# A fused attention and feed-forward layer: wo's rows centred on chip, the second norm's row turned ahead of a branch, one strided mask product per bank

## The chip, the cores and the metric

The kernel runs on 8 cores of one Trainium2 chip. Each core holds the whole program and computes its own 128 of the 1024 rows (every eighth row of the sequence); no core talks to another. The time of an execution is that of its slowest core, in device microseconds. TensorE (PE) does matrix products and transposes, ScalarE (ACT) and VectorE (DVE) read and write SBUF and PSUM, GpSimd (POOL) only SBUF; SyncE (SP) issues loads. The engines run their own streams of instructions and meet at semaphores.

## The reference

One decoder layer with normalisation both before and behind each half, in float32; the feed-forward weights are integers with scales:

```python
x = x + _layernorm(_L0_attn_ref(_layernorm(x), Wq, Wk, Wv, Wo))   # (1, 1024, 512), 32 heads of 16, 8 key groups, causal, rope
x = x + _layernorm(_L0_ffn_ref(_layernorm(x), gate_wq, gate_scale, up_wq, up_scale, down_wq, down_scale))

def _layernorm(x, axis=-1, eps=1e-05):
    return (x - mean(x)) / sqrt(var(x) + eps)
# attention ends with: out @ Wo.T
# feed-forward: h = silu(gate) * up;  h @ (down_wq * down_scale).T, hidden width 1792
```

## The kernel before

**Precision.** Products run on a fast float32 form. An operand is therefore split into a high part (a cast) and a low part (the rest, by a subtraction), and a product is high*high + high*low + low*high. The weights `wo_raw` (four pieces of 128 x 512) are split by GpSimd in the steps `WO_SPLIT` 0 to 3: a cast to `wo_hi`, a subtraction to `wo_lo`.

**Stages.** First the nine tiles of `x` (eight for keys and values, the core's own for queries) are normalised, turned and projected. Then eight groups of heads are worked through. For a group g, TensorE computes scores (steps `S`), VectorE takes row maxima of them (line 800), GpSimd splits the maxima into `m_hl` (step `MP`, lines 586 and 588), TensorE turns them (step `M`), and ScalarE puts them into `qT`. TensorE then computes the shifted scores in five banks of blocks (steps `ST`, g, bank), adds a mask to each block with a product of `late_sb` (64 columns per block; three of the five banks hold two blocks), and ScalarE takes exponentials into `prob` (line 673). The values are summed per unit of four groups (steps `PV`): unit 0 within group 4, unit 1 in group 7 and behind it.

**Looks.** The feed-forward weights are exact in the fast form only if they are small. So every piece of 1024 columns is looked at once: ScalarE squares seven pieces (line 686), VectorE multiplies fourteen pieces with themselves and takes the maximum (line 818, both inputs are the same piece of SBUF). VectorE does two looks in group 4, between score maxima, and the others behind the last score maxima, around its steps `B` (normalisation of a unit's values, once TensorE has turned them) and `AX`. The largest value becomes a flag, and TensorE branches on it (`LARGE`, line 1107) into the feed-forward; the other branch is never taken with these inputs.

**Order.** Every engine's stream is written by hand in `schedule()`: it appends steps to four lists, and each engine runs its list in order. GpSimd's list has `MP` 0 to 6; the four `WO_SPLIT` stand behind `MP` 1 to 4. `MP` 7 is VectorE's. ScalarE's list has two looks ahead of group 0 and five at the end.

**The attention's end and the second norm.** `AX` turns the attention's result, `WO` multiplies it (12 products of 512 columns into one bank, line 962). VectorE takes statistics (`Y1_STATS`), GpSimd the inverse root (line 522), and VectorE writes `x2 = y * rstd + x2` (line 838), where `x2` held the core's own tile of `x`. Then statistics and mean of `x2` follow (steps `X2_STATS`, `X2`), and `x2n = x2 - mean` (line 845). `x2n` is turned by TensorE inside the branch, behind two clock products; ScalarE casts the result (`x2T_hi`, line 695), VectorE subtracts (`x2T_lo`, line 848), three clock products are issued meanwhile, and the gate and up products begin. Clock products (`keep_clock`, steps `WARM`, `bank<-no_data`) compute nothing; they keep TensorE at work. The mean of the attention's result is taken out of `x2` afterwards, by a column `shift` that GpSimd adds (line 606).

Of the kernel before, what the change touches and what calls it, by code (L numbers as in the profile page):

```python
# [21 lines left out]
P = 128  # L22
# [11 lines left out]
CG = 4  # L34
# [49 lines left out]
def schedule():  # L84
# [94 lines left out]
    pool += [("MP", 1), ("WO_SPLIT", 0)]  # L179
    for g in range(NKV):  # L180
# [3 lines left out]
        if g == CG:  # L184
            dve += dve_looks[:1]
# [3 lines left out]
        if g == CG:  # L189
            dve += dve_looks[1:2]  # L190
# [27 lines left out]
    pe += [("WARM", 5, TURNED[0]), ("MOST",), ("WARM", 5, TURNED[0]), ("LARGE",)]  # L218
# [20 lines left out]
def decoder_layer(nc, x, x_own, w_kv, w_q, wo, ffn_gu, ffn_down, gate_scale, up_scale, down_scale, mask_s, late_key,  # L239
                  ident, rope_k, rope_q, out):  # L240
    es = ExitStack()
    with es:
# [21 lines left out]
        shift = sb("shift", [P, 2])  # L264
# [52 lines left out]
        x2n = sb("x2n", [P, HID])  # L317
# [28 lines left out]
        for b in range(4):  # L346
# [28 lines left out]
        x2_ready, x2n_ready, x2t_done, x2hi_ready, x2lo_ready = (sem("x2_ready"), sem("x2n_ready"), sem("x2t_done"),  # L375
                                                                 sem("x2hi_ready"), sem("x2lo_ready"))
        shift_ready, x2s_ready = sem("shift_ready"), sem("x2s_ready")
# [132 lines left out]
        def _(pool):  # L510
# [34 lines left out]
            for item in POOL_STEPS:  # L545
# [43 lines left out]
                elif kind == "WO_SPLIT":  # L589
                    h = item[1]  # L590
                    if h == 0:
                        pool.wait_ge(wo_loaded, 16)
# [3 lines left out]
                elif kind == "Y1":  # L596
                    inverse_root(ATT)

                    nc.gpsimd.tensor_scalar(shift[:, 0:1], mv[:, ATT, 0:1], rstd[:, ATT:ATT + 1], -1.0, ALU.mult, ALU.mult).then_inc(shift_ready, 1)
                elif kind == "X2":  # L600
                    inverse_root(RES)
                elif kind == "XU":

                    pool.wait_ge(x2n_ready, 1)
                    pool.wait_ge(shift_ready, 1)
                    nc.gpsimd.tensor_scalar(x2[:], x2[:], shift[:, 0:1], None, ALU.add).then_inc(x2s_ready, 1)
# [3 lines left out]
        def _(act):  # L610
            for item in ACT_STEPS:
# [69 lines left out]
                elif kind == "LOOK":  # L681
# [38 lines left out]
        def _(dve):  # L720
# [23 lines left out]
            for item in DVE_STEPS:  # L744
# [496 lines left out]
```

## Time and profile before

| | before |
|---|---|
| median of 3 runs | 124.36 us (124.2 to 124.97) |
| the profiled execution | 123.96 us |
| span of its slowest core, 6 | 122.2 us |
| spans of the 8 cores | 120.5 to 122.2 us |
| mean granted TensorE clock of the 8 cores | 0.958 to 0.994 |
| busy share of TensorE, VectorE, ScalarE, GpSimd | 85%, 75%, 56%, 37% |
| chain that ended last, by engine | TensorE 50%, VectorE 16%, issue 9%, ScalarE 4% |

The page cuts the span into 40 slices of 3.05 us. Its row of granted clocks shows full speed (9, that is 90% or more) everywhere but in slices 3 to 5 (about 6 to 15 us) and in the last one; a digit of 5 is half the clock, 1.2 of 2.4 GHz. The DMA queues are idle from slice 21 (about 61 us) on. The busy share of an engine is an average over stages with different limits, and a wait is put down to the operation that ended last before it. The profiled execution is 0.4 us faster than the median of the runs.

### The profile page before, as it was taken

The numbers are of one execution on the slowest core, as the hardware profiler recorded it, in microseconds if no ns is written. First come the engines' busy times: TensorE is split into PE (matmuls) and PEld (weight loads), VectorE is DVE, ScalarE is ACT, GpSimd is POOL, SyncE is SP. The second block draws the span as 40 slices with busy tenths as digits, with TensorE's granted clock in tenths as the row PEclk, the third lists the DMA queues.
The fourth block names the chain that finished last, engine by engine and source line by source line (L and its number), as shares of the span: only waits on it lengthen the run. The fifth ranks groups of instructions, "written<-read, shape, count | busy, mean of one in ns | idle before, by whom it ended". The sixth has DMA issues, their size and how long they took to land.

```text
span 122.2 us, 2113 instructions; the slowest of 8 cores (120.5 to 122.2 us)
## 1 busy us (share of the span) xinstructions
PE 103.6 (85%) x706; PEld 75.2 (62%) x706; DVE 91.3 (75%) x193; ACT 67.9 (56%) x133; POOL 44.8 (37%) x91
## 2 busy tenths in 40 slices
PE   6645989799787799999999998996996999999900
PEld 2115988588677547777745676652653688888700
DVE  5438798876896899999996399999986335547462
ACT  4051485964677996898835589696750122405100
POOL 7832389898859312656740100000014300000020
PEclk9985599999999999999999999999999999999997
DMA  2999999999999999999300000000000000000002
GB/s 82 193 320 280 310 304 283 149 276 349 333 338 338 346 338 365 359 347 329 156 0 0 5 0 0 0 0 0 8 0 0 0 0 0 0 0 5 8 0 86
DMA packets 3900, 18.04 MB, mean 148 GB/s; under 512 B 688, under 2 KB 1456, under 8 KB 2992
## 3 DMA queue, kind: packets, MB, share of 16 engines
q0 software_dynamic: 720, 11.01, 27.0%
q1 hardware_dynamic: 3168, 6.87, 20.7%
q8 instruction: 7, 0.11, 0.4%
q14 instruction: 5, 0.04, 0.2%
HBM read 17.62 MB, written 0.26 MB: 146 GB/s over the span
## 4 chain that ended last, share of the span: by engine, by line
PE 50%; DVE 16%; issue 9%; ACT 4%; POOL 1%; DVEq 0%; ACTq 0%
PE bank L962 28%; PE score L962 19%; DVE looked_dve L818 3%; DVE score L800 2%; PE score L978 2%; PE bank L978 2%; DVE xn L757 1%; DVE xT_lo L784 1%; DVE stats L730 1%; ACT k_st L652 1%; ACT qT L660 1%; ACT xT_hi L627 1%; DVE q_cos L424 1%; POOL rstd L522 1%; DVE q_sin L426 1%
## 5 line engine op out<-in xcount | busy, mean ns | idle before, releaser
L800 DVE CUSTOM_DVE_ANT_0 score<-score,mask_sb 128x512 f32<-128x512 f32 (+3 forms) x32 | 25.6, 853 | 3.9 <-PE score L962 3.8
L522 POOL TENSOR_TENSOR rstd<-mv,expo 128x1 f32<-128x1 f32 x12 | 7.7, 642 | 48.5 <-DVE mv L737 48.5
L673 ACT ACTIVATE prob<-bank 128x512 f32<-128x512 f32 (+2 forms) x40 | 20.4, 559 | 8.4 <-PE bank L962 7.4
L962 PE MATMUL bank<-qT,kT 128*128 128x512 f32 (+3 forms) x64 | 16.9, 332 | 1.0 <-ACT prob L673 0.3
L962 PE MATMUL bank<-no_data 128*128 128x512 bf16 x43 | 13.5, 436 | 2.2 <-issue 1.2
L962 PE MATMUL score<-kT,qT 128*128 128x512 f32 (+1 forms) x48 | 15.1, 396 | 0.1
L962 PEld LDWEIGHTS bank<-qT,kT 128*128 128x128 f32 x64 | 10.6, 188 | 5.8 <-ACT prob L673 2.9
L978 PE MATMUL bank<-ident_sb,xn 128*128 128x128 f32 x36 | 6.7, 315 | 6.3 <-DVE xn L757 3.8
L978 PEld LDWEIGHTS bank<-ident_sb,xn 128*128 128x128 f32 x36 | 4.5, 158 | 8.9 <-DVE xn L757 5.8
L962 PE MATMUL bank<-prob,v_sb 128*32 128x448 f32 (+7 forms) x128 | 9.2, 411 | 0.0
L962 PE MATMUL bank<-late_sb 128*128 128x64 bf16 x64 | 8.8, 199 | 0.0
L730 DVE BATCH_NORM_STATS2 stats<-x_sb 128x6 f32<-128x512 f32 x8 | 5.5, 687 | 4.2 <-DMA x_sb<-x 4.2
L586 POOL CAST m_hl<-rowmax 128x4 fp32r<-128x4 f32 x7 | 2.2, 314 | 16.9 <-DVE rowmax L800 16.9
L962 PEld LDWEIGHTS bank<-no_data 128*128 128x128 bf16 x43 | 3.9, 107 | 7.2 <-issue 4.9
L818 DVE CUSTOM_DVE_ANT_0 looked_dve<-w_down 128x1024 bf16<-128x1024 f32 x7 | 8.2, 1219 | 0.0
L962 PEld LDWEIGHTS score<-kT,qT 128*128 128x128 f32 x48 | 7.3, 191 | 1.2 <-issue 0.8
L627 ACT CAST xT_hi<-bank 128x512 fp32r<-128x512 f32 x9 | 5.3, 587 | 4.1 <-PE bank L978 4.0
L686 ACT ACTIVATE looked<-w_gu_first 128x1024 bf16<-128x1024 f32 x7 | 7.4, 1057 | 0.2
L784 DVE TENSOR_TENSOR xT_lo<-bank,xT_hi 128x512 fp32r<-128x512 f32 x9 | 6.2, 687 | 1.4 <-ACT xT_hi L627 1.2
L701 ACT ACTIVATE gate_sb<-gate_sb,rstd 128x512 f32<-128x512 f32 (+1 forms) x4 | 2.7, 670 | 7.3 <-DVE gate_sb L880 7.2
L962 PE MATMUL bank<-w_gu_first,x2T_hi 128*128 128x512 f32 x24 | 6.7, 400 | 0.0
L978 PE MATMUL bank<-ident_sb,k_st 128*128 128x128 f32 x32 | 5.0, 280 | 2.0 <-DVE k_st L780 2.0
(144 smaller groups left out, 245.2 us busy)
## 6 DMA issues: line engine op xcount, KB each, us to landing
w_gu_first<-ffn_gu POOLq DMA_DIRECT2D x3, 2048.0 KB, 17.0
w_down<-ffn_down POOLq DMA_DIRECT2D x1, 3584.0 KB, 21.8
x_sb<-x SPq DMA_DIRECT2D x8, 256.0 KB, 10.2
wq_raw<-w_q SPq DMA_DIRECT2D x1, 1024.0 KB, 9.8
wo_raw<-wo SPq DMA_DIRECT2D x1, 1024.0 KB, 14.1
w_gu_last<-ffn_gu POOLq DMA_DIRECT2D x1, 1024.0 KB, 11.9
gate_sc<-gate_scale SPq DMA_DIRECT2D x1, 896.0 KB, 11.3
wkv_raw<-w_kv SPq DMA_DIRECT2D x1, 512.0 KB, 5.6
```

The lines of the kernel that those rows point to most:

```text
L522: nc.gpsimd.tensor_tensor(rstd[:, slot:slot + 1], mv[:, slot, 1:2], expo[:], ALU.pow).then_inc(rstd_ready, 1)
L586: nc.gpsimd.tensor_copy(m_hl[:, g, :, 0], rowmax[:, g]).then_inc(mhi_ready, 1)
L627: nc.scalar.copy(xT_hi[:, s % 2].rearrange("p k q -> p (k q)"), bank[TURNED[s % 2]][:]).then_inc(xhi_ready, 1)
L673: nc.scalar.activation(prob[:, g % CG, PROB_AT[b]:PROB_AT[b + 1]], bank[SHIFTED[turn % 3]][:, ST_FIRST[b]:ST_FIRST[b] + ST_WIDTH[b]], ACT. ...
L686: nc.scalar.activation(looked[:, 0:width], look_at(LOOKS[k]).bitcast(F32), ACT.Square, accum_out=squares[:, k:k + 1]).then_inc(look_ready, 1)
L701: nc.scalar.activation(gate_sb[:, n % 2, 0:width], gate_sb[:, n % 2, 0:width], ACT.Silu, scale=rstd[:, RES:RES + 1]).then_inc(silu_ready, 1)
L730: nc.vector.bn_stats(stats[:, slot, 0:6], src).then_inc(stats_ready, 1)
L784: nc.vector.tensor_tensor(xT_lo[:, s % 2].rearrange("p k q -> p (k q)"), bank[TURNED[s % 2]][:], xT_hi[:, s % 2].rearrange("p k q -> p (k ...
L800: op = nc.vector.tensor_tensor_reduce(sc, sc, mask_sb[:, S - width:S], 1.0, -3 * BIG, ALU.add, ALU.max, rowmax[:, g, qb:qb + 1])
L818: nc.vector.tensor_tensor_reduce(looked_dve[:, k % 2], piece, piece, 1.0, 0.0, ALU.mult, ALU.max, squares[:, at:at + 1]).then_inc(dve_look ...
L962: return nc.tensor.matmul(o, l, r, start=start, stop=stop)
L978: op = nc.tensor.transpose(b[:, P * k:P * (k + 1)], source(k), ident_sb[:])
```

## The change

Three things change.

1. `wo` is centred on chip. ScalarE sums each row of each of the four pieces of `wo_raw` (an accumulating copy, step `WO_SUM`, inside group 4). GpSimd multiplies the sum by -1/512 and adds it to the piece in place, before it splits the piece; the splits move from behind `MP` 1 to 4 to behind `MP` 5 and `MP` 6. With centred rows the attention's result has mean zero in every row.
2. The core's own tile is centred in place in `x2` in the first norm. `x2` is therefore already centred when the second norm is to be applied, and it is turned directly (step `XU` of TensorE, ahead of `LARGE`). `x2n`, `shift` and two clock products disappear. GpSimd adds the own tile's mean back to `x2` behind the transposes.
3. In a bank with two blocks, one mask product with a strided output of 2 x 64 columns takes the place of two products.

```diff
@@ schedule
-    pool += [("MP", 1), ("WO_SPLIT", 0)]
+    pool.append(("MP", 1))
...
+            act += [("WO_SUM", 0), ("WO_SUM", 1)]
...
+            act += [("WO_SUM", 2), ("WO_SUM", 3)]
...
             pool.append(("MP", g + 2))
-            if g + 1 < GQ:
-                pool.append(("WO_SPLIT", g + 1))
+            if g + 1 >= CG:
+                pool += [("WO_SPLIT", 2 * (g + 1 - CG) + h) for h in range(2)]
...
-    pe += [("WARM", 5, TURNED[0]), ("MOST",), ("WARM", 5, TURNED[0]), ("LARGE",)]
+    pe += [("WARM", 5, TURNED[0]), ("MOST",), ("WARM", 5, TURNED[0]), ("XU",), ("LARGE",)]
@@ GpSimd
                 elif kind == "WO_SPLIT":
                     h = item[1]
-                    if h == 0:
-                        pool.wait_ge(wo_loaded, 16)
+                    pool.wait_ge(wo_sum_ready, h + 1)
+                    nc.gpsimd.tensor_scalar(wo_mean[:, h:h + 1], wo_sum[:, h:h + 1], -1.0 / HID, 0.0, ALU.mult, ALU.add).then_inc(wo_mean_ready, 1)
+                    pool.wait_ge(wo_mean_ready, h + 1)
+                    nc.gpsimd.tensor_scalar(wo_raw[:, h], wo_raw[:, h], 1.0, wo_mean[:, h:h + 1], ALU.mult, ALU.add).then_inc(wo_centred, 1)
+                    pool.wait_ge(wo_centred, h + 1)
                     nc.gpsimd.tensor_copy(wo_hi[:, h], wo_raw[:, h]).then_inc(wo_hi_ready, 1)
...
-                    nc.gpsimd.tensor_scalar(shift[:, 0:1], mv[:, ATT, 0:1], rstd[:, ATT:ATT + 1], -1.0, ALU.mult, ALU.mult).then_inc(shift_ready, 1)
...
-                    pool.wait_ge(x2n_ready, 1)
-                    pool.wait_ge(shift_ready, 1)
-                    nc.gpsimd.tensor_scalar(x2[:], x2[:], shift[:, 0:1], None, ALU.add).then_inc(x2s_ready, 1)
+                    pool.wait_ge(x2t_done, 1)
+                    pool.wait_ge(mean_ready, RES + 1)
+                    nc.gpsimd.tensor_scalar(x2[:], x2[:], 1.0, mv[:, OWN_AT, 0:1], ALU.mult, ALU.add).then_inc(x2s_ready, 1)
@@ ScalarE
+                elif kind == "WO_SUM":
+
+                    h = item[1]
+                    act.wait_ge(wo_loaded, 16)
+                    nc.scalar.activation(looked[:, 0:HID], wo_raw[:, h], ACT.Copy, accum_out=wo_sum[:, h:h + 1]).then_inc(wo_sum_ready, 1)
+                    act.wait_ge(wo_sum_ready, h + 1)
@@ VectorE
-                    if s >= 2:
+                    if s >= 2 and s != OWN_AT:
                         dve.wait_ge(xt_done, s - 1)
-                    nc.vector.tensor_scalar(xn[:, s % 2], x_tile(s), mv[:, s, 0:1], None, ALU.subtract).then_inc(xn_ready, 1)
+                    nc.vector.tensor_scalar(centred(s), x_tile(s), mv[:, s, 0:1], None, ALU.subtract).then_inc(xn_ready, 1)
...
-                    dve.wait_ge(mean_ready, RES + 1)
-                    nc.vector.tensor_scalar(x2n[:], x2[:], mv[:, RES, 0:1], None, ALU.subtract).then_inc(x2n_ready, 1)
@@ TensorE
-                        for n, (_, _, _, valid) in enumerate(ST_BANKS[b]):
-                            op = mm(o[:, valid:valid + QW], late_sb[:, 0:P], late_sb[:, P:P + QW], False, n == len(ST_BANKS[b]) - 1)
+                        own_keys = [valid for *_, valid in ST_BANKS[b]]
+                        apart = own_keys[-1] - own_keys[0]
+                        if apart:
+                            cols = o[:, own_keys[0]:own_keys[0] + apart + QW].rearrange("p (n c) -> p n c", c=QW)[:, ::apart // QW]
+                            op = mm(cols, late_sb[:, 0:P], late_sb[:, P:P + QW].unsqueeze(1).broadcast_to([P, 2, QW]), False, True)
...
+                elif kind == "XU":
+                    pe.wait_ge(x2_ready, 1)
+                    transposed(bank[1], lambda k: x2[:, P * k:P * (k + 1)]).then_inc(x2t_done, 1)
...
-                keep_clock(2, TURNED[0])
-                pe.wait_ge(x2n_ready, 1)
-                transposed(bank[1], lambda k: x2n[:, P * k:P * (k + 1)]).then_inc(x2t_done, 1)
                 keep_clock(3, TURNED[0])
```

GpSimd's stream before, from the fourth step `MP` (group 3) on; `m_hl<-rowmax` and the subtraction under it are one step `MP`, `wo_hi` and `wo_lo` one `WO_SPLIT`:

```order
L586 CAST m_hl<-rowmax 128x4
L588 TENSOR_TENSOR m_hl<-rowmax,m_hl 128x4
L593 CAST wo_hi<-wo_raw 128x512
L595 TENSOR_TENSOR wo_lo<-wo_raw,wo_hi 128x512
L586 CAST m_hl<-rowmax 128x4
L588 TENSOR_TENSOR m_hl<-rowmax,m_hl 128x4
L593 CAST wo_hi<-wo_raw 128x512
L595 TENSOR_TENSOR wo_lo<-wo_raw,wo_hi 128x512
L586 CAST m_hl<-rowmax 128x4
L588 TENSOR_TENSOR m_hl<-rowmax,m_hl 128x4
L586 CAST m_hl<-rowmax 128x4
L588 TENSOR_TENSOR m_hl<-rowmax,m_hl 128x4
```

The same engine after the change, from `MP` 5 on; what follows the last row here is the rest of `WO_SPLIT` 2 and all of `WO_SPLIT` 3:

```order
L592 CAST m_hl<-rowmax 128x4
L594 TENSOR_TENSOR m_hl<-rowmax,m_hl 128x4
L598 TENSOR_SCALAR wo_mean<-wo_sum 128x1
L600 TENSOR_SCALAR wo_raw<-wo_raw,wo_mean 128x512
L602 CAST wo_hi<-wo_raw 128x512
L604 TENSOR_TENSOR wo_lo<-wo_raw,wo_hi 128x512
L598 TENSOR_SCALAR wo_mean<-wo_sum 128x1
L600 TENSOR_SCALAR wo_raw<-wo_raw,wo_mean 128x512
L602 CAST wo_hi<-wo_raw 128x512
L604 TENSOR_TENSOR wo_lo<-wo_raw,wo_hi 128x512
L592 CAST m_hl<-rowmax 128x4
L594 TENSOR_TENSOR m_hl<-rowmax,m_hl 128x4
```

Before, a split of two operations stood between two steps `MP`, and nothing between `MP` 5 and `MP` 6. Now two splits of four operations each stand between `MP` 5 and `MP` 6, and two more behind `MP` 6.

TensorE's stream before, from the last clock products behind `WO` to the first gate products (`TENSOR_LOAD`, `ISA` and `COMPARE_AND_BRANCH` are the reading of the flag and the branch):

```order
L962 MATMUL bank<-no_data 128x512 x5
L1107 TENSOR_LOAD large_w
L1107 ISA x2
L1179 COMPARE_AND_BRANCH
L962 MATMUL bank<-no_data 128x512 x2
L978 MATMUL score<-ident_sb,x2n 128x128 x4
L962 MATMUL bank<-no_data 128x512 x3
L962 MATMUL bank<-w_gu_first,x2T_hi 128x512 x4
```

The same place after the change (`x` is the tile `x2` with its number left out):

```order
L973 MATMUL bank<-no_data 128x512 x5
L989 MATMUL score<-ident_sb,x 128x128 x4
L1126 TENSOR_LOAD large_w
L1126 ISA x2
L1195 COMPARE_AND_BRANCH
L973 MATMUL bank<-no_data 128x512 x3
L973 MATMUL bank<-w_gu_first,x2T_hi 128x512 x4
```

The four transposes moved from behind the branch to ahead of the reading of the flag, and two clock products are gone.

ScalarE's stream after the change, in group 4; before, the rows of `wo_raw` were not there:

```order
L680 ACTIVATE prob<-bank 128x512
L700 ACTIVATE looked,wo_sum<-wo_raw 128x512 x2
L680 ACTIVATE prob<-bank 128x512
L700 ACTIVATE looked,wo_sum<-wo_raw 128x512 x2
L680 ACTIVATE prob<-bank 128x512
```

Two sums stand behind the exponential of ST(4,0), and two behind that of ST(4,1).

## Rows read from the trace of the kernel before

**Rows 1.** Chain that ended last, core 6: start us, length us, engine, tile, line

```profile
70.25 1.23 DVE score L800
...
79.66 1.14 DVE looked_dve L818
...
86.88 3.03 PE score L962 x12
...
92.36 1.13 issue
93.49 0.60 PE bank L962 x2
...
95.20 7.60 PE bank L962 x32
```

**Rows 2.** TensorE's timeline, core 6, ahead of WO: start, us, engine, line, operation

```profile
85.55 0.65 PE L978 MATMUL score<-ident_sb,at_n 128*128 128x128 f32 x4 [0.39 <-DVE at_n L826]
```

**Rows 3.** VectorE's timeline, core 6, second norm

```profile
91.55 0.75 DVE L838 SCALAR_TENSOR_TENSOR x<-score,rstd,x 128x512 f32<-128x512 f32 x1
...
93.30 0.49 DVE L845 TENSOR_SCALAR x2n<-x,mv 128x512 f32<-128x512 f32 x1
```

**Rows 4.** TensorE's timeline, core 6, group 5: mask products and M(6)

```profile
69.46 0.20 PE L962 MATMUL bank<-late_sb 128*128 128x64 bf16 x1
...
70.28 0.23 PE L962 MATMUL bank<-late_sb 128*128 128x64 bf16 x2
...
71.09 0.40 PE L962 MATMUL bank<-ident_r,m_hl 128*2 128x128 f32 x4
```

**Rows 5.** ScalarE's timeline, core 6: exponential of ST(4,1)

```profile
64.25 0.60 ACT L673 ACTIVATE prob<-bank 128x512 f32<-128x512 f32 x1 [1.45 <-PE bank L962]
```

**Rows 6.** GpSimd's timeline, core 6, groups 3 to 5

```profile
58.63 0.61 POOL L593 CAST wo_hi<-wo_raw 128x512 fp32r<-128x512 f32 x1
59.32 1.30 POOL L595 TENSOR_TENSOR wo_lo<-wo_raw,wo_hi 128x512 fp32r<-128x512 f32 x1
61.71 1.06 POOL L586 CAST m_hl<-rowmax 128x4 fp32r<-128x4 f32 x1 [1.09 <-DVE rowmax L800]
...
69.14 0.19 POOL L586 CAST m_hl<-rowmax 128x4 fp32r<-128x4 f32 x1 [6.09 <-DVE rowmax L800]
```

**Rows 7.** VectorE's timeline, core 6, looks in group 4, maxima of group 7

```profile
61.50 1.22 DVE L818 CUSTOM_DVE_ANT_0 looked_dve<-w_gu_first 128x1024 bf16<-128x1024 f32 x1
...
63.90 1.22 DVE L818 CUSTOM_DVE_ANT_0 looked_dve<-w_gu_first 128x1024 bf16<-128x1024 f32 x1
...
73.52 0.17 DVE L807 CAST m_hl<-rowmax 128x4 fp32r<-128x4 f32 x1
```

**Rows 8.** Timelines, wkv_lo: core 0 GpSimd, core 0 VectorE, core 3 VectorE

```profile
8.42 1.27 POOL L560 TENSOR_TENSOR wkv_lo<-wkv_raw,wkv_hi 128x512 fp32r<-128x512 f32 x1 [2.67 <-ACT wkv_hi L617]
...
9.03 1.21 DVE L762 TENSOR_TENSOR wkv_lo<-wkv_raw,wkv_hi 128x512 fp32r<-128x512 f32 x1
...
7.66 0.67 DVE L762 TENSOR_TENSOR wkv_lo<-wkv_raw,wkv_hi 128x512 fp32r<-128x512 f32 x1
```

**Rows 9.** Timelines of GpSimd and VectorE, core 6, last projections

```profile
32.26 0.63 POOL L424 TENSOR_TENSOR k_cos<-k_raw,rope_k_sb 128x128 f32<-128x128 f32 x1
...
32.51 0.67 DVE L424 TENSOR_TENSOR q_cos<-q_raw,rope_q_sb 128x256 f32<-128x256 f32 x1
...
35.03 0.41 DVE L424 TENSOR_TENSOR q_cos<-q_raw,rope_q_sb 128x256 f32<-128x256 f32 x1
```

**Rows 10.** GpSimd's timeline, core 6, second norm

```profile
91.62 0.26 POOL L599 TENSOR_SCALAR shift<-mv,rstd 128x1 f32<-128x1 f32 x1
...
94.30 1.57 POOL L606 TENSOR_SCALAR x<-x,shift 128x512 f32<-128x512 f32 x1
```

**Rows 11.** Busy us and count per engine, then PEclk, DMA share, GB/s; TensorE's timeline

```profile
9.00:12.00 3.00, 1.43 (x7) 1.43 (x8) 2.68 (x5) 0.27 (x1) 0.88 (x2) 0.50 0.99 302
...
7.34 0.66 PE L978 MATMUL bank<-ident_sb,xn 128*128 128x128 f32 x4 [2.41 <-DMA ident_sb<-ident]
```

More of the change, by code:

```diff
@@ L263, in decoder_layer @@
         expo = sb("expo", [P, 1])
-        shift = sb("shift", [P, 2])
+        wo_sum = sb("wo_sum", [P, GQ])
+        wo_mean = sb("wo_mean", [P, GQ])
         rowmax = sb("rowmax", [P, NKV, QB])
@@ L316, in decoder_layer @@
             kT = sb("kT", [P, NKV // 2, S], F32R, st)
-        x2n = sb("x2n", [P, HID])
+        sb("kT_rest", [P, HID])
         x2T_hi = sb("x2T_hi", [P, HT, P], F32R)
@@ L374, in decoder_layer @@
         ax_done, ahi_ready, alo_ready, wo_done = sem("ax_done"), sem("ahi_ready"), sem("alo_ready"), sem("wo_done")
-        x2_ready, x2n_ready, x2t_done, x2hi_ready, x2lo_ready = (sem("x2_ready"), sem("x2n_ready"), sem("x2t_done"),
-                                                                 sem("x2hi_ready"), sem("x2lo_ready"))
-        shift_ready, x2s_ready = sem("shift_ready"), sem("x2s_ready")
+        x2_ready, x2t_done, x2hi_ready, x2lo_ready = sem("x2_ready"), sem("x2t_done"), sem("x2hi_ready"), sem("x2lo_ready")
+        x2s_ready = sem("x2s_ready")
+        wo_sum_ready, wo_mean_ready, wo_centred = sem("wo_sum_ready"), sem("wo_mean_ready"), sem("wo_centred")
         dve_look_ready, look_ready, most_ready, turned_ready, flag_ready = (
@@ L392, in x_tile, with centred @@
             return x2[:] if SEQ[s] == OWN else x_sb[:, SEQ[s]]
+        def centred(s):
+            return x2[:] if s == OWN_AT else xn[:, s % 2]
         def kv_count(s):
@@ L999, in _ @@
                         pe.wait_ge(xlo_ready, s - 1)
-                    transposed(bank[TURNED[s % 2]], lambda k: xn[:, s % 2, P * k:P * (k + 1)]).then_inc(xt_done, 1)
+                    transposed(bank[TURNED[s % 2]], lambda k: centred(s)[:, P * k:P * (k + 1)]).then_inc(xt_done, 1)
                 elif kind == "PJ":
@@ L1072, in _ @@
                             pe.wait_ge(late_ready, 1)
-                        for n, (_, _, _, valid) in enumerate(ST_BANKS[b]):
-                            op = mm(o[:, valid:valid + QW], late_sb[:, 0:P], late_sb[:, P:P + QW], False, n == len(ST_BANKS[b]) - 1)
+                        own_keys = [valid for *_, valid in ST_BANKS[b]]
[3 more added lines that the diff above has]
+                            op = mm(cols, late_sb[:, 0:P], late_sb[:, P:P + QW].unsqueeze(1).broadcast_to([P, 2, QW]), False, True)
+                        else:
+                            op = mm(o[:, own_keys[0]:own_keys[0] + QW], late_sb[:, 0:P], late_sb[:, P:P + QW], False, True)
                     op.then_inc(shifted_done, 1)
```

## The prediction

> **What bounds the kernel now.** I read the page first (TensorE busy 85% of the span, VectorE 75%, GpSimd 37%), then the chain of work that ended last in order of time, then each engine's timeline around the places that the diff touches. The reader is to see three stretches of that chain. Up to 70.25 us it runs on TensorE through the head groups. From 70.25 to 85.5 it sits on VectorE, which never rests there: score row maxima, six looks at `w_down`, the first normalisation, three looks, the second normalisation. TensorE is idle for 0.39 us right before it turns `at_n` at 85.55 [rows 1, 2], so whatever is put into VectorE's way in that run is added to the end one for one. The third stretch is the tail: flag, branch (1.13 us in which TensorE waits for nothing that the profile shows), two clock products (0.60), the transposes of the centred row, three clock products, first gate product at 95.20 [rows 1].
>
> **Tail: the row is centred ahead of the branch.** Before, the row to be turned was ready at 93.30 + 0.49 = 93.79, behind statistics, mean and subtraction, and the first gate product started 1.41 later. Now `x2` itself is turned, ready at 91.55 + 0.75 = 92.30 [rows 3], while its statistics run beside the transposes and end before VectorE is wanted for `x2T_lo`. By data alone the gate could start at 92.30 + 1.41 = 93.7. The branch ends later: from the flag at 92.36 TensorE has the same items ahead of the gate as before, in another order, less the two clock products of 0.60 us. So the gain is 0.6; where the loading of the flag overlaps the four transposes it is up to 1.1. I take -0.7, bounds -0.5 and -1.1. The subtraction that VectorE no longer does (0.49) is part of this, not more. GpSimd's addition of the mean to `x2` now waits for the transposes and has until the last operation, some 20 us: 0; it would cost its 1.6 only if that cover were gone.
>
> **The strided mask product.** 24 fewer in all, 18 of them up to group 5, while TensorE carries the chain. The columns written are as many as before. A pair is 0.23 long and a single one 0.20 [rows 4], so at most 0.03 each, 0.5 in all; at least 0, since the strided product has a pair's columns. I take -0.2.
>
> **Sums of wo on ScalarE.** Four accumulating copies of 512 columns: a 512-column exponential takes 0.60, and with the reading of the accumulator I estimate 0.75 each, two behind ST(4,0) and two behind ST(4,1). ScalarE sits idle for 1.45 us before the probabilities of ST(4,1) at 64.25 [rows 5]: the first pair runs from 62.8 to 64.3. Their cost is 0; uncovered it would be 3. Own tile centred in place: a wait is dropped, nothing moves: 0.
>
> **Splitting wo on GpSimd is where the change pays.** Before, the four splits (cast 0.61, subtraction 1.30 [rows 6]) lay in groups 0 to 3, where VectorE's score maxima, which read PSUM, ran beside them. Now each is four operations long; two lie ahead of the row maxima of group 6 and two behind them, in the time of the looks. Looks and GpSimd exclude each other: the four-column cast at 61.71 takes 1.06 instead of the 0.19 of its like [rows 6] and ends when the look that began at 61.50 does [rows 7]. The reverse is seen on core 0: VectorE's `wkv_lo`, begun inside GpSimd's, took 1.21 where core 3's took 0.67, and ended 0.55 after GpSimd's, so it lost 0.54 and began in effect 0.12 before GpSimd's record ends [rows 8]. When both wait, GpSimd gets in between two VectorE operations: on core 6 `k_cos`, issued at 32.26, ended at 32.89, and VectorE's `q_cos`, issued at 32.51, took 0.67 instead of 0.41 [rows 9]. I expect looks and GpSimd operations to take turns.
>
> The unknown is the new scalar operation on 512 columns. The cast of that shape, with one SBUF input too, takes 0.61. GpSimd's one-step addition of a column took 1.57 [rows 10], but with its second step empty, while a two-step one on one column is at 0.26 hardly above the 0.19 of the small cast. I put it at 0.68, near the cast, and keep 1.57 as the other end. The Trainium skill (GPSIMD Engine Reference, section 3.1) has a loop of at most two steps run at 1.03 cycles an element, an estimate of 0.44 us for 512 before dispatch. This case's cast agrees with it, the row of 1.57 does not; by the rule the sum would be that of the forecast, by the row that of rival A.
>
> Worked through with 0.68 and times as before: first sum ready at 63.5; small scale 0.26 and scale 0.68, to 64.5; the cast waits out the look of 63.90 (to 65.5) and ends at 66.1, the subtraction at 67.4, the second piece at 70.5, the maxima of group 6 at 71.1. TensorE wanted them at 71.09 [rows 4]: +0.1. With 1.57 they come at 72.95, +1.9, and everything behind M(6) on TensorE, S(7,1) among it, and so VectorE, goes with it. Then the third piece's subtraction runs from 72.9 to 74.2, across VectorE's own cast of maxima at 73.52 [rows 7]: +0.6. Every further operation of length d between two looks costs about d - 0.2, since ends overlap (0.12 on core 0; a look of 1.22 counts 1.14 in the chain, 0.08 less [rows 1]): small scales 0.06 twice, scale 0.48, cast 0.41, subtraction 1.10, together 2.1. VectorE's run becomes **2.7** longer (4.1 with 1.57).
>
> The Trainium skill speaks against this change (SBUF — State Buffer, section "Who interferes with whom"): a VectorE instruction with two SBUF inputs and a GpSimd instruction that reads SBUF lock the same ports for their whole length, and the second one blocks. This case's trace agrees in both directions, with the numbers above.
>
> **The clock.** TensorE's wait before `at_n` grows from 0.39 to about 3.1 us. On this core an idle stretch of 2.41 us (before 7.34) was followed by a granted clock of 0.50 in the window from 9 to 12 [rows 11], the lower level, 1.2 GHz. At that level WO's 12 products, 3.03 us in the chain [rows 1], take up to twice as long. Bounds 0 and +3.3 with the transposes; I take +2.2.
>
> Sum against the profiled execution: 123.96 + 0.1 + 2.7 + 2.2 - 0.7 - 0.2 = 128.1. The median of the runs lies 0.4 above the profiled one, so **128.5 us**.
>
> **The rivals.** A: the scale takes 1.57. Then +1.9 + 4.1 + 2.6 (clock) - 0.9 = +7.7, 132.1 us. For it: the row of the same operation and shape; against: its empty step, and the cast.
> B: turns as forecast, but the clock stays up: 126.3. For it: the page shows no drop from 16 us to the end of TensorE's work; against: the drop after 2.41 us.
> C, which ends on the other side: the splits lie beside the looks almost unhindered. The looks follow so closely that GpSimd would have only the stretches in which VectorE reads PSUM, or two inputs that are one and the same piece do not block. Then only tail and masks count, -0.9: 123.5, no slower. It decides when VectorE loses under 0.9 in all. In a mixed form GpSimd is starved, `wo_lo` is late for WO by some 2 us, and the time is about 127. For C: the trace of before has no GpSimd operation inside a run of looks. Against: [rows 6 to 9].
>
> **How the numbers follow.** Forecast 0.42, B 0.18, A 0.20, C 0.20. About 1% is what a measurement of this kernel can tell from no change, here 123.1 to 125.6. Faster needs C with tail and masks at their large ends (-1.6): 0.08. Within 1%: the rest of C and a little of B, 0.17. Slower: 0.75. The range runs from C's middle, 123.4, to just above A, 132.5, and leaves out half of C and the upper part of A. The forecast's own range is 127 to 129.5.
>
> **What would show it.** Right: in the run before the first normalisation looks of 1.6 to 2.4 us instead of 1.22, one per GpSimd operation; the maxima of group 6 split near 71 (73 in A); the second normalisation near 88; a granted clock under 1 at WO; 2.3 instead of 2.9 us from `x2` to the first gate product. The length of GpSimd's 512-column scale tells forecast from A. Wrong: looks of 1.22 throughout with all splits done before 80, or GpSimd operations stretched over several looks each.

## The result and the profile after

| | before | after |
|---|---|---|
| median of runs on one chip | 124.28 us (123.5 to 124.97, 4 runs) | 125.87 us (125.25 to 126.46, 4 runs) |
| ratio of the times, 95% interval | | 1.0139 [1.0103, 1.0175] |
| the profiled execution | 123.96 us | 126.46 us |
| spans of the 8 cores | 120.5 to 122.2 us | 121.9 to 124.7 us |

The change makes the kernel 1.4% slower. The time lies inside the recorded range of 123.4 to 132.5, but below the 127 to 129.5 that was given to the forecast's own mechanism, and 128.5 us was too high: of the forecast +4.1 us, +1.6 came. (Here and below, ratios with an interval leave out executions over 1.5% above the fastest of their kernel, 2 of 12 of the kernel "spread" and 2 of 6 of "spread, one clock product", none of the others; medians hold all.) The profile after is of core 5, the slowest. Its row of the granted clock in 40 slices of 3.12 us shows the first difference:

```profile
PE   6633999989888899999999989971998999999800
...
PEclk9995599999999999999999999999589999999995
```

Before, all digits between slice 5 and the last were 9. Now slices 29 and 30 (about 87 to 93 us) show 5 and 8, right behind slice 28, in which TensorE's busy digit is 1. The timeline of TensorE on core 5 (start, us, engine, line, operation, then idle time before it and what ended it) shows why; it answers to [rows 2] and to the line of WO in [rows 1]:

```profile
83.56 1.03 PE L973 MATMUL bank<-no_data 128*128 128x512 bf16 x4
87.12 0.66 PE L989 MATMUL score<-ident_sb,at_n 128*128 128x128 f32 x4 [2.54 <-DVE at_n L839]
...
88.46 0.95 PE L973 MATMUL score<-wo_hi,at_hi 128*128 128x512 f32 x1
89.20 0.63 PE L973 MATMUL score<-wo_lo,at_hi 128*128 128x512 f32 x1
...
91.26 0.40 PE L973 MATMUL score<-wo_hi,at_hi 128*128 128x512 f32 x1
```

The wait for VectorE grew from 0.39 to 2.54 us, and the first products of WO behind it take up to 0.95, then 0.63 and at last the ordinary 0.40. On this core the granted clock was 1.00 all through the wait and fell between 87.5 and 88 us, 0.4 to 0.9 us after TensorE had started again; it was 0.50, the lower of the two levels (1.2 of 2.4 GHz), until about 91.2. VectorE's timeline of the same core, from its own cast of maxima to the two normalisations:

```profile
73.02 0.35 DVE L820 CAST m_hl<-rowmax 128x4 fp32r<-128x4 f32 x1
...
73.53 1.23 DVE L831 CUSTOM_DVE_ANT_0 looked_dve<-w_down 128x1024 bf16<-128x1024 f32 x1
...
74.68 1.22 DVE L831 CUSTOM_DVE_ANT_0 looked_dve<-w_down 128x1024 bf16<-128x1024 f32 x1
...
75.82 1.62 DVE L831 CUSTOM_DVE_ANT_0 looked_dve<-w_down 128x1024 bf16<-128x1024 f32 x1
...
77.38 1.62 DVE L831 CUSTOM_DVE_ANT_0 looked_dve<-w_down 128x1024 bf16<-128x1024 f32 x1
...
78.93 2.30 DVE L831 CUSTOM_DVE_ANT_0 looked_dve<-w_down 128x1024 bf16<-128x1024 f32 x1
...
81.16 1.22 DVE L831 CUSTOM_DVE_ANT_0 looked_dve<-w_down 128x1024 bf16<-128x1024 f32 x1
...
82.30 0.25 DVE L837 RECIPROCAL inv_sum<-score 128x16 f32<-128x16 f32 x1
```

and GpSimd's timeline, same core, the splits of the last two pieces:

```profile
69.89 0.19 POOL L592 CAST m_hl<-rowmax 128x4 fp32r<-128x4 f32 x1
70.16 0.20 POOL L594 TENSOR_TENSOR m_hl<-rowmax,m_hl 128x4 fp32r<-128x4 f32 x1
...
70.61 0.69 POOL L600 TENSOR_SCALAR wo_raw<-wo_raw,wo_mean 128x512 f32<-128x512 f32 x1
...
72.07 1.28 POOL L604 TENSOR_TENSOR wo_lo<-wo_raw,wo_hi 128x512 fp32r<-128x512 f32 x1
73.31 0.20 POOL L598 TENSOR_SCALAR wo_mean<-wo_sum 128x1 f32<-128x1 f32 x1
73.61 2.77 POOL L600 TENSOR_SCALAR wo_raw<-wo_raw,wo_mean 128x512 f32<-128x512 f32 x1
76.44 1.48 POOL L602 CAST wo_hi<-wo_raw 128x512 fp32r<-128x512 f32 x1
78.00 2.14 POOL L604 TENSOR_TENSOR wo_lo<-wo_raw,wo_hi 128x512 fp32r<-128x512 f32 x1
```

Read the two together. Three looks are long, by 0.40, 0.40 and 1.08 us against 1.22. GpSimd's scale (0.69 when free) was issued at 73.61, within the look of 73.53; it did not get in at that look's end (74.68) but at the next one's (75.82), and the look issued there took 1.62. The cast (0.61 when free) waited for 77.38, the subtraction (1.28) for 78.93. So each takes its own length from VectorE less 0.2 to 0.3. VectorE's cast of maxima took 0.35 instead of 0.17 [rows 7]: it was issued inside the third piece's subtraction and ended with it (72.07 + 1.28 = 73.35).

To compare kernels on all cores at once I took from each core's timelines the starts of ten operations; the table has, for the one profiled execution of each kernel, the median over the 8 cores of the time from one to the next. First maxima: line 813 (800 before) for the first score part. First look at `w_down`: start of VectorE's run. Normalisation 1, 2: the reciprocals of the two steps `B`. `y` ready: the statistics behind WO. `x2`: the operation of line 851 (838 before). Gate: first product with `x2T_hi`. Last result read: VectorE's first reading of what the last products wrote (`y_sb`, line 957, 946 before).

| us | before | after | masks only | early | more clock products | subtractions | fills | transposes behind | spread | spread, one clock product | late sum |
|---|---|---|---|---|---|---|---|---|---|---|---|
| first maxima to VectorE's first look | 20.18 | 20.07 | 20.11 | 20.07 | 20.08 | 20.09 | 20.07 | 20.07 | 20.09 | 20.17 | 20.34 |
| to first maxima of group 7 | 8.73 | 8.67 | 8.67 | 8.67 | 8.66 | 8.68 | 8.67 | 8.67 | 8.66 | 8.68 | 8.67 |
| to first look at `w_down` | 3.59 | 3.80 | 3.59 | 3.59 | 3.79 | 3.78 | 3.78 | 3.78 | 3.80 | 3.78 | 3.78 |
| to normalisation 1 | 6.88 | 8.78 | 6.88 | 6.88 | 8.77 | 9.31 | 8.77 | 8.77 | 6.88 | 6.88 | 6.88 |
| to normalisation 2 | 4.06 | 4.06 | 4.06 | 4.06 | 4.06 | 5.10 | 4.05 | 4.06 | 4.06 | 4.06 | 4.06 |
| to `y` ready | 5.16 | 6.45 | 5.17 | 5.16 | 5.16 | 6.42 | 5.72 | 5.19 | 5.15 | 5.16 | 5.16 |
| to `x2` | 1.60 | 1.61 | 1.60 | 1.60 | 1.60 | 1.67 | 1.67 | 1.61 | 1.61 | 1.61 | 1.61 |
| to gate | 3.62 | 2.32 | 3.62 | 2.32 | 2.32 | 2.39 | 2.32 | 3.57 | 2.31 | 2.14 | 2.14 |
| to the last result read | 21.15 | 21.20 | 21.14 | 21.19 | 21.20 | 21.20 | 21.20 | 21.12 | 21.20 | 21.08 | 21.08 |

Before and after differ by -0.17 (the first two lines), +0.21, +1.90, +1.29, -1.30 and +0.05, together +2.0; the medians of whole runs differ by 1.59. The 0.4 between them can lie ahead of the first maxima, which start at scattered times on the cores (39.6 to 41.4 us), in executions in which the clock fell on fewer cores than the seven of the profiled one, or in the scatter of four runs; it was not followed further.

### The profile page after: what moved, and what is told of

Same layout as the page of the kernel before. It is cut to its first block, busy times and chain, and to the rows that moved or that the text cites. A ratio compares the mean times of both kernels' runs of the same rounds, so it can differ in the third digit from the quotient of the medians.

```text
span 124.7 us, 2077 instructions; the slowest of 8 cores (121.9 to 124.7 us)
## 1 busy us (share of the span) xinstructions
PE 104.4 (84%) x680; PEld 76.0 (61%) x680; DVE 93.4 (75%) x192; ACT 70.1 (56%) x141; POOL 51.1 (41%) x98
## 4 chain that ended last, share of the span: by engine, by line
PE 51%; DVE 13%; issue 10%; ACT 4%; POOL 3%; DVEq 0%; ACTq 0%
PE bank L973 28%; PE score L973 19%; DVE looked_dve L831 3%; DVE score L813 2%; PE score L989 2%; PE bank L989 2%; POOL rstd L528 1%; ACT k_st L659 1%; DVE xn L770 1%; ACT qT L667 1%; ACT xT_hi L634 1%; DVE q_rot L433 1%; DVE q_cos L430 1%; DVE k_st L793 1%; ACT kT L653 1%
## 5 line engine op out<-in xcount | busy, mean ns | idle before, releaser
L528 POOL TENSOR_TENSOR rstd<-mv,expo 128x1 f32<-128x1 f32 x12 | 8.3, 690 | 41.3 <-DVE mv L750 41.2
L989 PE MATMUL bank<-ident_sb,xn 128*128 128x128 f32 x32 | 6.1, 319 | 6.2 <-DVE xn L770 3.5
L831 DVE CUSTOM_DVE_ANT_0 looked_dve<-w_down 128x1024 bf16<-128x1024 f32 x7 | 10.1, 1489 | 0.0
L973 PE MATMUL bank<-late_sb 128*128 128x128 bf16 (+1 forms) x40 | 8.8, 219 | 0.0
L831 DVE CUSTOM_DVE_ANT_0 looked_dve<-w_gu_first 128x1024 bf16<-128x1024 f32 x5 | 6.4, 1305 | 0.0
## 6 DMA issues: line engine op xcount, KB each, us to landing
w_down<-ffn_down POOLq DMA_DIRECT2D x1, 3584.0 KB, 20.7
```

The lines of the kernel that those rows point to most:

```text
L528: nc.gpsimd.tensor_tensor(rstd[:, slot:slot + 1], mv[:, slot, 1:2], expo[:], ALU.pow).then_inc(rstd_ready, 1)
L831: nc.vector.tensor_tensor_reduce(looked_dve[:, k % 2], piece, piece, 1.0, 0.0, ALU.mult, ALU.max, squares[:, at:at + 1]).then_inc(dve_look ...
L973: return nc.tensor.matmul(o, l, r, start=start, stop=stop)
L989: op = nc.tensor.transpose(b[:, P * k:P * (k + 1)], source(k), ident_sb[:])
```

## The experiments

The theory: GpSimd's operations that read SBUF take turns with VectorE's looks, which lengthens VectorE's run, and the longer wait of TensorE lets its clock fall (P); the tail is shorter because the transposes stand ahead of the branch (T). The rivals: ScalarE's sums delay the groups (S); the clock falls for another reason than that wait (K); the tail's gain is the removed subtraction (U). All edits are against the kernel after unless said otherwise; `...` marks lines left out of an edit.

**Masks only** (`e1_masks`), the kernel before with the third part of the change alone:

```diff
-for n, (_, _, _, valid) in enumerate(ST_BANKS[b]):
-    op = mm(o[:, valid:valid + QW], late_sb[:, 0:P], late_sb[:, P:P + QW], False, n == len(ST_BANKS[b]) - 1)
+own_keys = [valid for *_, valid in ST_BANKS[b]]
+apart = own_keys[-1] - own_keys[0]
+if apart:
+    cols = o[:, own_keys[0]:own_keys[0] + apart + QW].rearrange("p (n c) -> p n c", c=QW)[:, ::apart // QW]
+    op = mm(cols, late_sb[:, 0:P], late_sb[:, P:P + QW].unsqueeze(1).broadcast_to([P, 2, QW]), False, True)
+else:
+    op = mm(o[:, own_keys[0]:own_keys[0] + QW], late_sb[:, 0:P], late_sb[:, P:P + QW], False, True)
```

> The kernel before with the strided mask product alone. Theory P (GpSimd's operations take turns with VectorE's looks, and the clock falls in the wait that this makes): from the first score maxima to the first look 20.07 us instead of 20.18, and 0.06 less from there to the maxima of group 7, together -0.17; the run of six looks stays at 6.88, no low clock before WO; time 124.1, ratio 0.998. Rival K (the clock falls because 24 products fewer leave TensorE less busy, not because of the wait): a granted clock of 0.5 near 85 us here too, time 125.4.

Measured 124.09 us against 124.21, ratio 0.9989 [0.9963, 1.0015]. In the table -0.13 in the first two lines, the other 0.04 of after's 0.17 being the splits' move out of the early groups, at most. The granted clock shows 9 in every slice but the last, so 24 products fewer don't bring it down. TensorE's timelines in group 5, before ([rows 4] has the later pairs) and with the strided product (core 1):

```profile
69.07 0.23 PE L962 MATMUL bank<-late_sb 128*128 128x64 bf16 x2
69.14 0.48 PE L962 MATMUL bank<-qT,kT 128*128 128x512 f32 x1
```

```profile
68.84 0.23 PE L962 MATMUL bank<-late_sb 128*128 128x128 bf16 x1
68.88 0.48 PE L962 MATMUL bank<-qT,kT 128*128 128x512 f32 x1
```

The record is as long, but the next product starts 0.04 behind it instead of 0.07. The masks are worth about 0.1 us, which the whole-run times can't tell from nothing.

**Early** (`e2_early`). Pieces 2 and 3 are split behind `MP` 2 and `MP` 3, without their sums and without being centred (this part of the computation is left out); pieces 0 and 1 as after. So no GpSimd operation lies beside the looks at `w_down`:

```diff
-            act += [("WO_SUM", 2), ("WO_SUM", 3)]
+            pass
...
-            if g + 1 >= CG:
-                pool += [("WO_SPLIT", 2 * (g + 1 - CG) + h) for h in range(2)]
+            if g < 2:
+                pool.append(("WO_RAW_SPLIT", g))
+            if g + 1 == CG:
+                pool += [("WO_SPLIT", h) for h in range(2)]
...
+                    nc.gpsimd.tensor_copy(wo_hi[:, 2 + h], wo_raw[:, 2 + h]).then_inc(wo_hi_ready, 1)
+                    pool.wait_ge(wo_hi_ready, h + 1)
+                    nc.gpsimd.tensor_tensor(wo_lo[:, 2 + h], wo_raw[:, 2 + h], wo_hi[:, 2 + h].bitcast(F32), ALU.subtract).then_inc(wo_lo_ready, 1)
...
```

> The changed kernel with pieces 2 and 3 of wo split in groups 0 and 1, without sum and centring (so the output lacks their mean), pieces 0 and 1 as in the change. Theory P: no GpSimd operation is left beside the looks, so from the first look of the run to the first normalisation 6.88 us instead of 8.78, TensorE waits 0.4 for the second normalisation, no low clock, 5.16 from the second normalisation to WO's statistics; the tail stays at 2.3. Time 124.28 - 0.17 - 1.30 = 122.8, ratio 0.988. Rival S (the sums on ScalarE inside group 4 delay the heads): two of four sums are left, so about half of the loss stays, 123.9. Rival K: the clock falls all the same, 124.1.

Measured 122.68 us against 124.21, ratio 0.9865 [0.9837, 0.9894]. All looks at `w_down` are back at 1.22 (groups of instructions of VectorE, profiled core: count, busy us, mean ns), where after has a mean of 1489 for the same seven:

```profile
L840 DVE CUSTOM_DVE_ANT_0 looked_dve<-w_down 128x1024 bf16<-128x1024 f32 x7 | 8.2, 1222 | 0.0
```

```profile
L831 DVE CUSTOM_DVE_ANT_0 looked_dve<-w_down 128x1024 bf16<-128x1024 f32 x7 | 10.1, 1489 | 0.0
```

With them the own cast (3.59), normalisation 1 (6.88) and the clock (5.16) are as before, and what is left is the gain of tail and masks. The groups are no slower with sums 0 and 1 in group 4, so these cost nothing. That all of +3.4 goes with the splits of two pieces is shown; which of their operations costs what is the next experiments' question.

**More clock products** (`e3_clock`): the wait of 2.5 us is filled.

```diff
-    pe += [("B", 1), ("WARM", 4, TURNED[0]), ("AX",), ("WARM", 3, TURNED[0]), ("WO",)]
+    pe += [("B", 1), ("WARM", 14, TURNED[0]), ("AX",), ("WARM", 3, TURNED[0]), ("WO",)]
```

> The changed kernel with 14 instead of 4 clock products ahead of AX, which fill TensorE's wait of 2.55 us. Theory P: the run of looks stays at 8.78, the clock stays up, from the second normalisation to WO's statistics 5.2 us instead of 6.45, time 125.87 - 1.3 = 124.6, ratio 1.003. Rival K (the low clock has another cause than the idle wait): 0.5 near 85 us all the same, 125.9. If ten products are too many they push at_n's transposes by at most 0.1.

Measured 124.89 us, ratio 1.0048 [1.0025, 1.007]; against after's 1.0139 that is 1.1 us back. TensorE's timeline, core 7:

```profile
84.06 3.18 PE L973 MATMUL bank<-no_data 128*128 128x512 bf16 x14
87.62 0.66 PE L989 MATMUL score<-ident_sb,at_n 128*128 128x128 f32 x4 [0.38 <-DVE at_n L839]
...
88.95 0.50 PE L973 MATMUL score<-wo_hi,at_hi 128*128 128x512 f32 x1
89.29 0.40 PE L973 MATMUL score<-wo_lo,at_hi 128*128 128x512 f32 x1
```

VectorE is as late as after (8.77), yet WO runs at 0.40 from its second product on and `y` is ready 5.15 to 5.19 behind normalisation 2 on every core. The clock is thus a second price of the wait, 1.3 us on a core where it falls, and goes when TensorE is kept busy. In the kernel after itself, seven cores have 6.36 to 6.51 and core 2, whose clock stayed up, has 5.20 after a wait of 2.57: the same wait does not always bring the fall.

**Subtractions** (`e4_subtractions`): four more GpSimd subtractions of 256 columns, into a tile nothing reads any more, behind the last split.

```diff
+                    if h == GQ - 1:
+                        for k in range(4):
+                            nc.gpsimd.tensor_tensor(rope_k_sb[:].rearrange("p a t d -> p (a t d)"), wo_hi[:, k, 0:HID // 2].bitcast(F32), wo_hi[:, k, HID // 2:HID].bitcast(F32), ALU.subtract).then_inc(wo_mean_ready, 1)
+                            pool.wait_ge(wo_mean_ready, GQ + 1 + k)
```

> The changed kernel with four more GpSimd subtractions of 256 columns (two SBUF inputs, about 0.65 us each, result unused) behind the last split. Theory P (turns): each that falls between two looks costs VectorE its length less 0.2, 0.45 us; one or two can fall beside the normalisations, which read PSUM. From the first look of the run to the second normalisation 12.84 us plus 0.9 to 1.8. Theory Q (VectorE's looks keep the ports when they follow closely, and only some GpSimd operations get in): plus at most 0.5, and subtractions stretched over two looks.

One run, 127.35 us. GpSimd's timeline, core 7, and behind it VectorE's, the looks beside the subtractions:

```profile
78.48 6.82 POOL L607 TENSOR_TENSOR rope_k_sb<-wo_hi 128x256 f32<-128x256 f32 x4
```

```profile
79.54 1.75 DVE L835 CUSTOM_DVE_ANT_0 looked_dve<-w_down 128x1024 bf16<-128x1024 f32 x1
...
82.98 1.74 DVE L835 CUSTOM_DVE_ANT_0 looked_dve<-w_gu_first 128x1024 bf16<-128x1024 f32 x1
84.65 1.73 DVE L835 CUSTOM_DVE_ANT_0 looked_dve<-w_gu_first 128x1024 bf16<-128x1024 f32 x1
```

Three looks are longer by 0.51 to 0.53, and the run up to normalisation 2 by 0.53 + 1.04 = 1.57: the first, third and fourth subtraction at the cost of one lengthened look each, at the upper end of what was expected. The second, issued at 80.28 and let in behind the look that ends near 81.2, fell beside the small operations of normalisation 1, which read PSUM, and cost nothing.

**Fills** (`e5_memsets`): the same, but each of the four is a fill with zero, which reads nothing. Against the kernel with the subtractions:

```diff
-                            nc.gpsimd.tensor_tensor(rope_k_sb[:].rearrange("p a t d -> p (a t d)"), wo_hi[:, k, 0:HID // 2].bitcast(F32), wo_hi[:, k, HID // 2:HID].bitcast(F32), ALU.subtract).then_inc(wo_mean_ready, 1)
+                            nc.gpsimd.memset(rope_k_sb[:].rearrange("p a t d -> p (a t d)"), 0.0).then_inc(wo_mean_ready, 1)
```

> The same with four fills of 256 columns by GpSimd instead of the subtractions: they write SBUF and read nothing. If looks and GpSimd exclude each other over the reading of SBUF alone, plus 0 against 12.84 us; if every GpSimd operation takes a turn, four times its length less 0.2, about plus 0.5.

One run, 126.51 us. GpSimd's timeline, core 7, and behind it VectorE's:

```profile
80.55 1.42 POOL L607 MEMSET rope_k_sb<- 128x256 f32 x4
```

```profile
81.63 1.22 DVE L835 CUSTOM_DVE_ANT_0 looked_dve<-w_down 128x1024 bf16<-128x1024 f32 x1
```

The four fills take 0.31 each and run across the end of one look and the start of the next without a turn; the look beside them is not longer, and the run of looks is after's in the table (8.77 and 4.05). So it is not GpSimd's activity that stalls looks, nor its writing, but operations that read SBUF. The 5.72 to `y` is a median between four cores with the low clock (6.24 to 6.59) and four without (5.15 to 5.20).

The Trainium skill (SBUF — State Buffer, section "Who interferes with whom") has a VectorE instruction with two SBUF inputs and a GpSimd instruction that reads SBUF exclude each other; looks, subtractions and fills here agree with it, the fills by costing nothing.

**Transposes behind the branch** (`e6_xu_behind`): `XU` goes back inside the branch, behind two clock products; the row is still `x2`, without the subtraction.

```diff
-    pe += [("WARM", 5, TURNED[0]), ("MOST",), ("WARM", 5, TURNED[0]), ("XU",), ("LARGE",)]
+    pe += [("WARM", 5, TURNED[0]), ("MOST",), ("WARM", 5, TURNED[0]), ("LARGE",)]
...
             def feed_forward(low):
+                keep_clock(2, TURNED[0])
+                pe.wait_ge(x2_ready, 1)
+                transposed(bank[1], lambda k: x2[:, P * k:P * (k + 1)]).then_inc(x2t_done, 1)
                 keep_clock(3, TURNED[0])
```

> The changed kernel with the four transposes of x2 behind the branch again, after two clock products, where those of x2n stood; VectorE's subtraction stays away. Theory T (the tail's gain comes from the order, transposes and ScalarE's cast beside the branch): from x2's writing to the first gate product 3.5 us instead of 2.32, nearly the 3.62 of before. Rival U (it comes from the missing subtraction and its wait): 2.3 to 2.9.

One run, 127.13 us; from `x2` to the gate 3.57 instead of 2.32. TensorE's timelines, this kernel (core 6) and the kernel after (core 5):

```profile
94.13 1.24 PE L973 MATMUL bank<-no_data 128*128 128x512 bf16 x5
96.44 0.60 PE L973 MATMUL bank<-no_data 128*128 128x512 bf16 x2 [1.07 <-issue]
96.88 0.60 PE L989 MATMUL score<-ident_sb,x 128*128 128x128 f32 x4
97.32 0.81 PE L973 MATMUL bank<-no_data 128*128 128x512 bf16 x3
98.15 1.19 PE L973 MATMUL bank<-w_gu_first,x2T_hi 128*128 128x512 f32 x4
```

```profile
95.26 0.66 PE L989 MATMUL score<-ident_sb,x 128*128 128x128 f32 x4
96.30 0.81 PE L973 MATMUL bank<-no_data 128*128 128x512 bf16 x3 [0.38 <-issue]
96.77 1.28 PE L973 MATMUL bank<-w_gu_first,x2T_hi 128*128 128x512 f32 x4
```

ScalarE's cast of the turned row, in the kernel before (core 6) and in the kernel after (core 5):

```profile
94.56 0.59 ACT L695 CAST x2T_hi<-score 128x512 fp32r<-128x512 f32 x1 [4.32 <-PE score L978]
...
95.95 0.59 ACT L708 CAST x2T_hi<-score 128x512 fp32r<-128x512 f32 x1 [4.14 <-PE score L989]
```

Of the tail's 1.30, 1.25 goes with the order and the two clock products, which this run brings back together, and 0.05 with the missing subtraction (before, it was done within the time of flag and branch). The two were not run apart; by the rows, the two clock products take 0.44 of it (96.44 to 96.88). With the transposes ahead of the reading of the flag, only 0.38 us is left of the 1.07 in which TensorE stood idle there. Before, the cast ended at 95.15 and the gate began at 95.20: it waited for the cast. After, the cast ended at 96.54 and the gate began at 96.77.

**Spread** (`e7_spread`), the same computation as after, with the splits placed where no look runs: piece 0 behind `MP` 2, 1 and 2 behind `MP` 5, 3 behind `MP` 6.

```diff
     maxima(0)
+    act.append(("WO_SUM", 0))
...
-            act += [("WO_SUM", 0), ("WO_SUM", 1)]
+            act += [("WO_SUM", 1), ("WO_SUM", 2)]
...
-            act += [("WO_SUM", 2), ("WO_SUM", 3)]
+            act += [("WO_SUM", 3)]
...
-            if g + 1 >= CG:
-                pool += [("WO_SPLIT", 2 * (g + 1 - CG) + h) for h in range(2)]
+            pool += [("WO_SPLIT", h) for h in {0: [0], 3: [1, 2], 4: [3]}.get(g, [])]
```

> The change complete, with GpSimd's work placed by theory P: sum 0 behind the first M on ScalarE (where it waits 0.63), split 0 in group 0, sums 1 and 2 behind ST(4,0), sum 3 behind ST(4,1), splits 1 and 2 behind the maxima of group 5, split 3 behind those of group 6. Theory P: all splits end by 73.5, before the run of looks; 6.88 for the run, no low clock, tail 2.3, sum 0 costs 0 to 0.2: 122.8 to 123.0, ratio 0.988 to 0.990. Rival S: four sums still there, so the time stays near 125.

Measured 123.2 us (12 runs) against 124.21, ratio 0.9904 [0.9874, 0.9933], 0.2 us above what was expected: faster than the kernel before by 1%, where the kernel after is slower by 1.4%. Looks of 1.22, normalisation 1 at 6.88, clock up. The 0.2 of VectorE's own cast of maxima stays (3.80), since the last split still stands ahead of it.

**Spread, one clock product** (`e8_spread_clock1`), to find what ends last ahead of the gate. Against the kernel "spread":

```diff
 def feed_forward(low):
-    keep_clock(3, TURNED[0])
+    keep_clock(1, TURNED[0])
```

> The kernel with the splits spread (sum and split 0 early, 1 and 2 behind the maxima of group 5, 3 behind those of group 6) and one clock product instead of three ahead of the gate. If the three products end last there, the gate starts 0.2 to 0.4 earlier, 2.0 to 2.15 instead of 2.31 behind x2's writing; if ScalarE's cast ends last, 2.2 to 2.3. Clock stays up. Time 122.9 to 123.2, ratio 0.988 to 0.991.

Measured 122.9 us (122.35 to 125.6, 6 runs) against 124.48, ratio 0.9852 [0.9826, 0.9877]; the two medians give 0.987. `x2` to gate is 2.14, 0.17 less. In the kernel after it was the clock products that ended last there, 0.2 behind ScalarE's cast; now the gate follows the cast's end by 0.05. The profiled run was the 125.6. ScalarE's timeline on its core 5 shows a risk of the spread order:

```profile
48.66 0.63 ACT L700 ACTIVATE looked<-wo_raw 128x512 bf16<-128x512 f32 x1 [3.76 <-DMA wo_raw<-wo]
```

Sum 0 stood ahead of the arrival of `wo` on that core: 3.76 us of waiting, and the first line of the table reads 24.56 there against 20.08 to 20.48 on the others. TensorE waited 3.02 us with it, and its granted clock was 0.52 from 50 to 52 us: the second price again. A late load costs time only in this order, so the 0.987 of the medians is the fairer figure for it. In the kernel "spread" core 1 waited 0.99 for the same load.

**Late sum** (`e9_late_sum`): sum 0 in group 2, behind the exponential of ST(2,0), and piece 0 split behind `MP` 4. Against the kernel "spread, one clock product":

```diff
-    act.append(("WO_SUM", 0))
+        if g == 2:
+            act.append(("WO_SUM", 0))
...
-            pool += [("WO_SPLIT", h) for h in {0: [0], 3: [1, 2], 4: [3]}.get(g, [])]
+            pool += [("WO_SPLIT", h) for h in {2: [0], 3: [1, 2], 4: [3]}.get(g, [])]
```

> The same as e8_spread_clock1, but sum 0 stands in group 2, behind the exponential of ST(2,0), and piece 0 is split behind MP 4. In the profiled run of e8_spread_clock1 ScalarE of core 5 waited 3.76 us for the DMA of wo ahead of sum 0 (and 0.85 us on core 6), and its first look at the weights came 24.56 us after its first score maxima, where the median core had 20.17. If sum 0 placed ahead of the end of that DMA is what cost core 5 its time, all eight cores now stand at 20.0 to 20.7 us between these marks (the sum takes 0.76 us of ScalarE, which waits 0.15 us for TensorE twice in a group, so up to 0.6 us may show once and be made good by the 0.69 us that ScalarE waits in group 4), and the spread of the times is smaller, median 122.3 to 122.8. If ScalarE's time in the groups is on the path, the marks are 0.6 us further apart on all cores and the median is 122.9 to 123.4. The rest as in e8_spread_clock1: looks of 1.22, 2.14 us from x2 to the first gate product.

Measured 122.96 us (122.52 to 123.56, 6 runs) against 124.32, ratio 0.9893 [0.9866, 0.992]. All cores stand at 20.33 to 20.36 in the first line: no wait for the load, and the sum costs 0.2 to 0.3 on every core. The marks lie where the first case put them, 20.0 to 20.7, but the median lies in the second case's range. It is that of the kernel with one clock product within what can be told (where the load is in time, the 0.2 in the table would favour the latter); that its longest execution is 123.56 and not 125.6 speaks for the late sum, but six runs don't decide it. Either of the two beats both kernels of this case.

## Why the prediction was off

The direction, the place of the loss and the mechanism were as forecast: VectorE's run of looks grows, TensorE's wait before `at_n` with it, the clock falls. The size was not: +4.1 against +1.6 in the medians (+2.0 in the table). Of the signs that were named, the looks came as said (1.62, 1.62 and 2.30); the maxima of group 6 were split at 70.4 and not 71, the second normalisation stood at 86.4 and not 88. Step by step:

- **Maxima of group 6, +0.1: 0.** They were split by 70.36, ahead of the 71.1 worked out, and the second line of the table is no longer than with the masks alone. The first piece's splitting began with its sum at 62.97 (62.78 + 0.19) instead of 63.5; 0.3 of that is core 5 of after running ahead of core 6 of before.
- **The scalar operation, 0.68 between 0.61 and 1.57: 0.69.** Rival A is gone, and choosing the cast as the nearest row was right; that 0.68 was hit to 0.01 within such bounds is luck.
- **VectorE's own cast, +0.6: +0.2. This step failed.** The third piece's subtraction was expected to run 0.7 us past the issue of the cast, and ran 0.33 past it (73.35 against 73.02), since GpSimd came through group 5 earlier than worked out; with the cast's own 0.17 inside that, 0.2 is left.
- **Turns, +2.1: +1.9** (0.40 + 0.40 + 1.08 us). The rule d - 0.2 held within 0.1; the small scale at 73.31 cost nothing, and GpSimd was passed over once, which cost VectorE nothing.
- **The clock, +2.2: +1.3. This step failed in its size.** The wait was 2.54 and not 3.1 us, and the low level reached half of WO's products, not all twelve. On core 5 the transposes still ran at full speed (0.66), the three clock products stretched without delaying WO, and WO's first six products took 2.80 us from first start to the seventh's (88.46 to 91.26) instead of 1.49 (86.88 to 88.37 before, core 6); from the seventh on they take 0.40. On cores 3, 6 and 7 the transposes were reached as well (1.11 to 1.12), and WO's later products less, for much the same sum. The term was read from how far WO could stretch, not from how much of it would be reached.
- **The tail, -0.7 with bounds -0.5 and -1.1: -1.30. This step failed, beyond its bound.** It took the transposes and the cast behind them as nearly as long a part of the path as before: 0.6 for the two clock products, and only 0.1 for what the branch would hide, at most 0.5. Before, two clock products (0.44 from start to start), the transposes up to the cast's start (0.63) and the cast with the step to the gate (0.64) followed the branch one after the other, 93.49 to 95.20, with the three clock products beside the cast. After, transposes and cast run beside the reading of the flag, the branch and the first clock products, and only the three clock products' 0.47 stand between branch and gate (96.30 to 96.77). So the order was worth about 0.8 and not 0.1. The sign "2.3 instead of 2.9" did not come true either: it counts from the end of `x2`'s writing, and so counted the time was 1.57 (95.20 to 96.77); the table's 2.32 counts from its start.
- **Masks, -0.2: -0.1 to -0.2. Sums on ScalarE, 0: 0,** as long as they stand in group 4; ahead of the load or in a full group they cost 4.4 us (on the core where the load was late) or 0.25.

So three terms failed, all in one direction: forecast 0.4, 0.9 and 0.6 us too slow, together 1.9 of the 2.1 between forecast and table. Rival B (clock stays up) is what core 2 and the experiment with more clock products show, but not the kernel; C fell with the first long look.

## What to carry to other kernels

Before work is moved to GpSimd's idle time, look at what VectorE does there: beside looks (two inputs from SBUF) each GpSimd operation that reads SBUF took its own length less 0.1 to 0.3 us from VectorE, a small cast of VectorE waited one out too (0.35 instead of 0.17), while beside operations that read PSUM it cost nothing. The same computation was 1.4% slower than before with the splits beside the looks and 1% faster with them beside the score maxima. A stall on the critical path can have a second price in TensorE's clock, to be read from the products behind it, and filling the wait takes that price away without mending the stall. TensorE work whose input is ready belongs ahead of a branch, where it hides part of it.

## What had not been expected of the hardware

- GpSimd's addition of a column to 128x512 float32 took 1.57 us as a one-step operation [rows 10] and takes 0.69 as multiplication by 1.0 and addition; timeline of GpSimd in the kernel after, core 5:

```profile
96.97 0.69 POOL L613 TENSOR_SCALAR x<-x,mv 128x512 f32<-128x512 f32 x1
```

  All eight cores show the same in either kernel (1.57; 0.69 to 0.70), so it is no chance wait. These are two kernels; the two forms were not put side by side in one.
- A GpSimd operation issued at the start of a run of looks was passed over once, on all eight cores (2.77 us for 0.69 of work), the later ones not.
- The same wait of 2.5 to 2.6 us brought the low clock on seven of eight cores in the kernel after, on four with the fills and on three with the transposes behind the branch; a wait of 4.1 us, with the subtractions, brought it on all eight. What decides it on a core stays open.
